# LoRA's weight splits in the slots' block, its slot products behind the route's; feature mix with scores in PSUM, values stored head-innermost, four value tiles behind the angles

## The edit

In feature_products the twelve value tiles are cut in two: eight before the norms' square root, four after the angles' products (TensorE) and after the copies of the turned heads (ScalarE). The values are stored with the head as the innermost index. In feature_mix the scores are reduced into PSUM, in two banks that only the transposes at the end use, and the multiply reads the values contiguously. In routed_lora the slot products move to the end of route's TensorE list, with a semaphore of their own for their weight; the splits of the weights move from route to lora_slots; the clearing of z moves to route; and in lora_slots the masked products go first, the weights of the choices last.

```diff
 def route(nc, k, tag, norm_tag, weight, bias, experts=8, loads=(), awaited=None,
-          pool_work=None, act_work=None, keep=None):
+          pool_work=None, act_work=None, pe_work=None, keep=None):
...
             last.then_inc(s.product, 1)
+            if pe_work is not None:
+                pe_work(pe)
...
+    EARLY = 8
...
-            for x in range(PRODUCT_TILES):
+            for x in range(EARLY):
                 made.product(pe, x, 0)
             pe.wait_ge(s.ready, 1)
             for turn in range(PAIRS + 1):
...
                 last.then_inc(s.feat, 1)
+            for x in range(EARLY, PRODUCT_TILES):
+                made.product(pe, x, 0)
 
         @block.scalar
         def _(act):
             for y in range(made.SLOTS):
                 made.load(act, y)
-            for x in range(PRODUCT_TILES):
+            for x in range(EARLY):
                 made.evict(act, x, PRODUCT_TILES)
             act.wait_ge(s.ssqm, 1)
             nc.scalar.activation(norm[:], ssqm[:], ACT.Sqrt).then_inc(s.norm, 1)
@@ -1633,6 +1638,8 @@
                 if p >= 2:
                     act.wait_ge(s.feat, p - 1)
                 nc.scalar.copy(rotT[:, p % 2, :], ps[:, p % 2, 0:3 * PT]).then_inc(s.copied, 1)
+            for x in range(EARLY, PRODUCT_TILES):
+                made.evict(act, x, PRODUCT_TILES)
             act.wait_ge(s.ready, 2)
             nc.scalar.activation(k.feat[:], near[:], ACT.Sin).then_inc(s.sined, 1)
             made.finish(act, PRODUCT_TILES)
...
-                nc.vector.tensor_tensor(k.vals[:, p, :], ps[0:PT, p, QKH * AD:], brow[:, QKH * AD:], ALU.add)\
+                nc.vector.tensor_tensor(k.vals[:, p, :].rearrange("q (d h) -> q h d", d=AD),
+                                        ps[0:PT, p, QKH * AD:].rearrange("q (h d) -> q h d", d=AD),
+                                        brow[:, QKH * AD:].rearrange("q (h d) -> q h d", d=AD), ALU.add)\
                     .then_inc(s.biased, 1)
...
-        score = sb(nc, ctx, "fm_score", [PT, 2, AH, AHKV])
...
+        score = ps[0:PT, 0:2, 0:AH * AHKV].rearrange("q s (h g) -> q s h g", h=AH)
...
                 nc.vector.tensor_tensor(prod2[:], score[:, p % 2].unsqueeze(2).broadcast_to([PT, AH, AD, AHKV]),
-                                        k.vals[:, p, :].rearrange("q (h d) -> q d h", d=AD).unsqueeze(1)
+                                        k.vals[:, p, :].rearrange("q (d h) -> q d h", d=AD).unsqueeze(1)
                                         .broadcast_to([PT, AH, AD, AHKV]), ALU.mult).then_inc(s.prod2, 1)
...
-def lora_slots(nc, k, a1):
+def lora_slots(nc, k, psv, z, s_product, split_high, split_low):
 
 
     ER = E1 * R1
     with ExitStack() as ctx:
         chosen = sb(nc, ctx, "ls_chosen", [PT, 2, PAIRS, E1])
-        z = sb(nc, ctx, "ls_z", [PT, 2, PAIRS, 128])
-        ps = pb(nc, ctx, "ls_ps", 1)
         pt = pb(nc, ctx, "ls_pt", 4)
-        s = sems(nc, ctx, "ls", "product onehot chosen weight scaled zeroed masked turned copied low summed")
+        s = sems(nc, ctx, "ls", "onehot chosen weight scaled masked turned copied low summed")
         block = ctx.enter_context(nc.Block())
-        psv = ps[0:PT, 0, :].rearrange("q (p n) -> q p n", p=PAIRS)
...
         @block.gpsimd
         def _(pool):
-            nc.gpsimd.memset(z[:], 0.0).then_inc(s.zeroed, 1)
+            split_low(pool)
 
         @block.tensor
         def _(pe):
-            for p in range(PAIRS):
-                for c in range(CC):
-                    last = nc.tensor.matmul(psv[:, p, :], k.xnT[:, c, p * PT:(p + 1) * PT], a1[:, c, :],
-                                            start=(c == 0), stop=(c == CC - 1))
-            last.then_inc(s.product, 1)
-
             for m in range(2):
                 for half in range(2):
                     pe.wait_ge(s.masked, 2 * PAIRS + 1 if m else PAIRS)
@@ -2380,6 +2380,7 @@
 
         @block.scalar
         def _(act):
...
+            split_high(act)
             for n in range(4):
                 act.wait_ge(s.turned, n + 1)
                 nc.scalar.copy(k.zs[:, 0, n // 2, (n % 2) * HALF:(n % 2 + 1) * HALF], pt[:, n, 0:HALF])\
@@ -2389,16 +2390,8 @@
...
             for m in range(2):
                 nc.vector.tensor_scalar(k.onehot[:, m], k.rank[:], float(m), None, ALU.is_equal).then_inc(s.onehot, 1)
-                dve.wait_ge(s.onehot, m + 1)
-                nc.vector.tensor_tensor(chosen[:, m], k.onehot[:, m], k.prob[:], ALU.mult).then_inc(s.chosen, 1)
-                dve.wait_ge(s.chosen, m + 1)
-                nc.vector.tensor_reduce(k.wchoice[:, m, :], chosen[:, m], AX.X, ALU.add).then_inc(s.weight, 1)
-
-                nc.vector.tensor_scalar_mul(k.onehotw[:, m], chosen[:, m], LSCALE).then_inc(s.scaled, 1)
-            dve.wait_ge(s.weight, 2)
-            nc.vector.tensor_tensor(k.wsum[:], k.wchoice[:, 0, :], k.wchoice[:, 1, :], ALU.add).then_inc(s.summed, 1)
-            dve.wait_ge(s.product, 1)
-            dve.wait_ge(s.zeroed, 1)
+            dve.wait_ge(s.onehot, 2)
+            dve.wait_ge(s_product, 1)
...
@@ -2413,6 +2406,14 @@
                 cols = slice((n % 2) * HALF, (n % 2 + 1) * HALF)
                 nc.vector.tensor_tensor(k.zs[:, 1, n // 2, cols], pt[:, n, 0:HALF], k.zs[:, 0, n // 2, cols],
                                         ALU.subtract).then_inc(s.low, 1)
+            for m in range(2):
+                nc.vector.tensor_tensor(chosen[:, m], k.onehot[:, m], k.prob[:], ALU.mult).then_inc(s.chosen, 1)
+                dve.wait_ge(s.chosen, m + 1)
+                nc.vector.tensor_reduce(k.wchoice[:, m, :], chosen[:, m], AX.X, ALU.add).then_inc(s.weight, 1)
+
+                nc.vector.tensor_scalar_mul(k.onehotw[:, m], chosen[:, m], LSCALE).then_inc(s.scaled, 1)
+            dve.wait_ge(s.weight, 2)
+            nc.vector.tensor_tensor(k.wsum[:], k.wchoice[:, 0, :], k.wchoice[:, 1, :], ALU.add).then_inc(s.summed, 1)
...
-        s = sems(nc, ctx, "rl", "loaded high low")
+        s = sems(nc, ctx, "rl", "a1_in loaded slot_product zeroed high low")
...
-        to_split = ((k.xs, k.xnT), (w1s, w1), (b1xs, b1x))
-
-        def high_parts(act):
-            for parts, src in to_split:
-                if src is w1:
-                    act.wait_ge(s.loaded, 16 * len(operands))
+        weights = ((w1s, w1), (b1xs, b1x))
+
+        def tokens_high(act):
+            nc.scalar.copy(k.xs[:, 0], k.xnT[:]).then_inc(s.high, 1)
+
+        def tokens_low(pool):
+            nc.gpsimd.memset(z[:], 0.0).then_inc(s.zeroed, 1)
+            pool.wait_ge(s.high, 1)
+            nc.gpsimd.tensor_tensor(k.xs[:, 1], k.xnT[:], k.xs[:, 0], ALU.subtract).then_inc(s.low, 1)
+
+        def weights_high(act):
+            for parts, src in weights:
                 nc.scalar.copy(parts[:, 0], src[:]).then_inc(s.high, 1)
 
-        def low_parts(pool):
-            for n, (parts, src) in enumerate(to_split):
-                pool.wait_ge(s.high, n + 1)
+        def weights_low(pool):
+            for n, (parts, src) in enumerate(weights):
+                pool.wait_ge(s.high, n + 2)
                 nc.gpsimd.tensor_tensor(parts[:, 1], src[:], parts[:, 0], ALU.subtract).then_inc(s.low, 1)
-            pool.wait_ge(s.low, len(to_split))
-
-
-        route(nc, k, "r1", "ln5", t["r1_w"], t["r1_b"], loads=[(dst[:], t[name], s.loaded) for dst, name in operands],
-              awaited=(s.loaded, 16 * len(operands)), pool_work=low_parts,
-              act_work=high_parts)
-        lora_slots(nc, k, a1)
+            pool.wait_ge(s.low, 1 + len(weights))
+
+        def slot_products(pe):
+            pe.wait_ge(s.a1_in, 16)
+            for p in range(PAIRS):
+                for c in range(CC):
+                    last = nc.tensor.matmul(psv[:, p, :], k.xnT[:, c, p * PT:(p + 1) * PT], a1[:, c, :],
+                                            start=(c == 0), stop=(c == CC - 1))
+            last.then_inc(s.slot_product, 1)
+
+        with ExitStack() as inner:
+            ps = pb(nc, inner, "ls_ps", 1)
+            psv = ps[0:PT, 0, :].rearrange("q (p n) -> q p n", p=PAIRS)
+            z = sb(nc, inner, "ls_z", [PT, 2, PAIRS, 128])
+            route(nc, k, "r1", "ln5", t["r1_w"], t["r1_b"],
+                  loads=[(dst[:], t[name], s.a1_in if name == "l_a1" else s.loaded) for dst, name in operands],
+                  awaited=(s.loaded, 16 * (len(operands) - 1)), pool_work=tokens_low, act_work=tokens_high,
+                  pe_work=slot_products)
+            lora_slots(nc, k, psv, z, s.slot_product, weights_high, weights_low)
         lora_mlp(nc, k, w1s, b1xs, b1, w2a2, b2x, b2)
```

## The program it belongs to

```
def _L1_attn_ref(...):                        # feature attention
    q = (x @ Wq.T + bq)  -> 16 heads of 16;  k, v: 8 heads of 16
    q, k = rotated by position
    def _softmax_kernel(x, R):
        x = x / jnp.maximum(norm(x), 1e-06)
        p = x @ R.T
        return concatenate([sin(p), cos(p)]) / sqrt(F)
    ...
    kv = einsum('bhsf,bhsd->bsfd', kp, v)     # per token, over the heads
    out = einsum('bhsf,bsfd->bhsd', qp, kv)
    return out.reshape(b, s, HID) @ Wo.T + bo # heads and tokens not swapped back

def _L1_ffn_ref(...):                         # LoRA experts, 8 of rank 8, the top 2
    probs = softmax(x @ W_r.T + b_r)
    w_topk, idx_topk = top_k(probs, 2)
    u1 = einsum('nd,erd->ner', x, A1)
    for k in range(2):
        oh = one_hot(idx_topk[:, k], E)
        z1 = (u1 * oh[:, :, None]).reshape(N, E * R)
        h = gelu(x @ W1.T + b1 + z1 @ B1_rf * SCALING)
        z2 = (einsum('nf,erf->ner', h, A2) * oh[:, :, None]).reshape(N, E * R)
        res = res + w_topk[:, k:k + 1] * (h @ W2.T + b2 + z2 @ B2_rf * SCALING)
```

## The kernel as it stood

| what | before |
|---|---|
| median of three runs | 3387.16 us (3377.94 to 3389.99) |
| profiled execution, its time | 3377.04 us |
| its span | 3374.9 us |
| mean granted TensorE clock | 0.938 |
| TensorE busy | 2965.1 us (88%) |
| VectorE busy | 1893.8 us (56%) |
| ScalarE busy | 1160.8 us (34%) |
| GpSimd busy | 1207.5 us (36%) |
| feature_products, first to last work | 1661.1 to 1735.2 us |
| feature_mix, first to last work | 1738.0 to 1832.0 us |
| route of routed_lora | 3210.1 to 3232.7 us |
| lora_slots | 3233.7 to 3245.9 us |

### One profiled run, no edit

The page is one execution under the profiler, slowest core; times in us unless marked ns, Lnnn a source line. Parts: engine busy times, 40 slices in busy tenths (PEclk is TensorE's granted clock), DMA queues, the critical chain, the costliest instruction groups (busy, mean ns, idle before and its releaser), DMA issues. The chain is left out here.

```text
span 3374.9 us, 44903 instructions
## 1 busy us (share of the span) xinstructions
PE 2965.1 (88%) x14908; PEld 2203.2 (65%) x14908; DVE 1893.8 (56%) x2952; ACT 1160.8 (34%) x1900; POOL 1207.5 (36%) x962
## 2 busy tenths in 40 slices
PE   6989998998989878859767859999999999999768
PEld 4548646653954564439433338888888888888665
DVE  5755865575666542222465537665656666666451
ACT  2232232223323221111122325555555545555330
POOL 1304232331423130023032446565655555554110
PEclk9899999999999989969878979999999999999979
DMA  1250043015003316668335221122212222221100
GB/s 41 69 147 8 13 122 95 14 55 149 20 21 111 106 57 279 269 226 302 135 112 177 84 101 62 62 83 62 77 63 71 74 65 72 72 77 44 38 39 11
DMA packets 256698, 311.13 MB, mean 92 GB/s; under 512 B 84560, under 2 KB 191008, under 8 KB 250672
## 3 DMA queue, kind: packets, MB, share of 16 engines
q1 hardware_dynamic: 195760, 193.44, 17.8%
q10 hardware_dynamic: 55920, 77.12, 7.1%
q0 software_dynamic: 4800, 37.63, 3.1%
HBM read 237.62 MB, written 73.29 MB: 92 GB/s over the span
## 5 line engine op out<-in xcount | busy, mean ns | idle before, releaser
L2248 POOL TENSOR_TENSOR gx_krms_sb<-gx_kmean_sb,minus_half_sb 125x4 f32<-125x4 f32 x192 | 193.8, 1009 | 439.8 <-DVE gx_kmean_sb L2295 439.8
L2116 PE MATMUL gx_ps_k<-ga_wk_sb,ga_piece_sb 128*125 128x512 f32 x1152 | 319.6, 416 | 7.6 <-PEq L1802 6.6
L2139 PE MATMUL gx_ps_s<-gx_khalf_sb,gx_qhalf_sb 128*112 128x500 f32 x1152 | 297.8, 404 | 28.5 <-issue 17.3
L2169 PE MATMUL gx_ps_o<-gx_pT_sb,gx_val_sb 125*128 125x224 f32 x1536 | 314.6, 355 | 0.1
L2309 DVE TENSOR_REDUCE gx_negmax_sb<-gx_ps_s 112x1 f32<-112x1500 f32 x128 | 220.2, 1720 | 155.2 <-PE gx_ps_s L2139 155.1
L2169 PEld LDWEIGHTS gx_ps_o<-gx_pT_sb,gx_val_sb 125*128 125x128 f32 x1536 | 280.7, 190 | 0.4 <-ACT gx_pT_sb L2195 0.3
L2139 PEld LDWEIGHTS gx_ps_s<-gx_khalf_sb,gx_qhalf_sb 128*112 128x112 f32 x1152 | 197.7, 178 | 82.4 <-issue 24.1
L2268 POOL TENSOR_TENSOR gx_khalf_sb<-gx_kT_sb,gx_khalf_sb 128x1500 fp32r<-128x1500 f32 x64 | 217.0, 3391 | 81.4 <-ACT gx_khalf_sb L2235 81.4
L2116 PEld LDWEIGHTS gx_ps_k<-ga_wk_sb,ga_piece_sb 128*125 128x125 f32 x1152 | 207.8, 190 | 46.8 <-issue 6.9
L473 PE MATMUL gv_psv<-gv_wv_sb,gv_vraw_sb 128*128 128x512 f32 x480 | 225.7, 618 | 14.2 <-ACT gv_vstage_sb L481 12.1
L2293 DVE TENSOR_REDUCE gx_kssq_sb<-gx_ksq_sb 125x4 f32<-125x512 f32 x192 | 131.6, 685 | 186.5 <-ACT gx_ksq_sb L2204 185.0
(11 more groups left out here) (324 smaller groups left out, 5778.7 us busy)
## 6 DMA issues: line engine op xcount, KB each, us to landing
gx_val_sb<-values_hbm SPq DMA_DIRECT2D x64, 768.0 KB, 4.7
values_hbm<-gv_vstage_sb ACTq DMA_DIRECT2D x120, 256.0 KB, 2.1
ca_kv_sb<-c_ctx SPq DMA_DIRECT2D x16, 1536.0 KB, 10.7
ca_kvT_sb<-c_ctxT SPq DMA_DIRECT2D x16, 1500.0 KB, 15.2
ga_raw_sb<-x_ctxT SPq DMA_DIRECT2D x48, 500.0 KB, 5.4
gv_vraw_sb<-c_pieces ACTq DMA_DIRECT2D x60, 256.0 KB, 2.7
values_hbm<-fm_vstage_sb ACTq DMA_DIRECT2D x44, 256.0 KB, 2.4
scratch_q<-gq_qT_sb SPq DMA_DIRECT2D x8, 896.0 KB, 3.6
```

Of the source, the lines that this page charges most:

```text
L2116: last = nc.tensor.matmul(ps_k[0:KT, tile % 2, :], piece[:, slot, a, c, lo:lo + KT], wk[:, b, c, :], start=((c, a, b) == terms[0]), stop=( ...
L2139: last = nc.tensor.matmul(ps_s[0:PT, b, 0:KS], qhalf[:, j, of_q, 2 * h:2 * h + 2, :], khalf[:, h // 2 % 2, of_k, b * KS:(b + 1) * KS], sta ...
L2169: last = nc.tensor.matmul(ps_o[:, 0, 0:2 * PT], val[0:KT, h // 2 % 2, x, :], pT[:, x], start=(x == 0), stop=(x == NKT - 1))
L2248: nc.gpsimd.tensor_tensor(krms[:, tile % 2], kmean[:, tile % 2], k.minus_half[0:KT, 0:4], ALU.pow)\
```

## Measured

The kernel now needs 0.54% less time.

The changed kernel takes 3371.04 us, the median of 12 runs (3356.61 to 3375.03); the kernel before takes 3388.9 us in the same session (12 runs, 3377.94 to 3396.77). The ratio is 0.9946, with a 95% interval of 0.9935 to 0.9956: 17.9 us less.

The account below looks back on a forecast made before the run. TensorE is busy for 88% of the span, but the order of small steps ending each block's last wait was taken to count. Savings of 5.8 + 1 + 11 + 1, about 19 us, gave 3368 us, range 3357 to 3379.

Parts of the forecast that it names:

- The square root behind twelve evictions: feature_products: with four fewer evictions ahead of ScalarE's square root, the reciprocal's 6.19 us wait shrinks; about 5.8 us saved.
- The mix: feature_mix: VectorE's multiply falls from 3.63 to about 2.3 us, 10 us hardly on the path; 0 to 3 us, 1 counted.
- The route: route: waits for the exponential and delays beside GpSimd's splits go, slot products follow route's products; block ends 11 us earlier.
- The slots: lora_slots: loses the 6.2 us wait, takes in 7 us of GpSimd splits that collide with plain subtractions; 1 us gained.
- The clock, as the way to the other side: Granted TensorE clock, 0.938, falls as idle stretches vanish; one point less costs some 30 us, so 3400 us; slower: chance 0.04.

Follow-up runs that it names:

- the LoRA part alone: Changes of route, lora_slots and routed_lora only, feature attention as before, against the kernel before: 3372.07 us against 3379.42, ratio 0.9972.
- the feature part alone: Four value tiles behind the angles, scores in PSUM, values head-innermost, LoRA as before, against the kernel before: 3375.75 us against 3379.42, ratio 0.9986.

## Afterwards

### Why the prediction was right

It said 3368 us, and 19 us gained: 5.8 in the first feature block, 1 in the mix, 11 in the route, 1 in the slots. The measured time is 3371.04 us, 17.9 us less than before (ratio 0.9946, 0.9935 to 0.9956). The main cause is LoRA's: its two blocks up to the last fell from 37.9 to 26.2 us, because VectorE's steps in the first of them no longer wait for an exponential behind the weight casts (7.1 us) nor run slowly beside GpSimd's splits of the weights (4.9 us). With the LoRA part alone the two blocks took 26.2 us too and the kernel 0.9972 (0.9960 to 0.9984) of its time before. The second cause is the square root of the norms, 6 us. With no change in the mix the blocks make 17.8 us. That this meets the measured 17.9 so closely is luck: the interval of the whole gain is 14.9 to 22.0 us, and the two parts timed alone in another session gave 7.4 us (LoRA, 5.4 to 13.5) and 3.7 us (feature attention, from nothing to 9.8). So it is the lengths of the blocks that carry the account, and not the kernel's time. The gain is also only just over the 0.5% to which the prediction gave a chance of 0.55; the interval lies on both sides of that mark.

- **The square root behind twelve evictions (5.8 us said).** Right: feature_products took 74.1 and 74.8 us in two runs with the old order and 68.3 to 68.6 in three with the new: the whole change, the feature part alone, and the whole change with the slot products put back to the slots' block. The idle time in front of the reciprocal went from 6.19 to 0.43 us. ScalarE, free and its function table loaded, now waited another 1.12 us for its input, so a further tile moved back would find nothing to gain there.
- **The mix (VectorE gains 10 us, the block 0 to 3).** Right that it stays hidden, and shown: with 12 of 44 value tiles left out, the mix takes 84.4 us with the old multiply and 71.8 us with the new one. With all 44 the row of value tiles ends the block, and VectorE's 12.6 us become idle time. The 1 us in the sum didn't show: the block took 94.0 and 98.6 us in the old form and 93.9, 96.0 and 96.9 in the new, and that scatter is larger than the term. VectorE gained 12.6 us and not 10, since besides the shorter multiply (2.29 against 3.63 us, eight times) the first one, which had taken 5.59 us, took 2.29 as well. In both forms ScalarE's list puts a wait for the last store, 2.12 us, ahead of the scaled copy that ends the block; the other order was not tried.
- **The route (11 us said).** Mechanism right, 10.4 measured (23.6 to 13.2 us from its first product to the next block's). The exponential left its place behind the weight casts (the sum behind it idle for 0.32 us, not 7.45), and VectorE's instructions were no longer held beside GpSimd's split: the probabilities 0.22 us, the comparison behind them 0.69, against 3.03 and 2.73. That is 7.1 and 4.9 us on VectorE, 1.6 us more than the block gained: the slot products now end it, 0.75 us after VectorE, and the route's own products took 0.8 us longer. No run parts the exponential's place from the split's. The Trainium skill, on the page "SBUF — State Buffer" under "Who interferes with whom", says that a VectorE instruction with two inputs in SBUF contends with a GpSimd instruction that reads SBUF, and under "Summary: rules for kernel authors" that the second one to issue is blocked in full until the first finishes. The trace agrees: the probabilities took 3.03 us, until GpSimd's 4.50 us split was over, and 0.22 us without it. The products at the end took 6.21 us as foreseen, but the route's own took 6.11 in place of 5.31, so the block ended 0.6 us later than said. That was the clock and not the change: over those products it was 0.50 where it had been 0.59, and with LoRA as before and twelve value tiles fewer in the mix they took 6.12 us at 0.50 too.
- **The slots (1 us said).** 1.4 us measured (14.35 to 13.0). The collision foreseen came: the plain subtraction of two SBUF operands took 4.45 us in place of 0.69, until GpSimd's first split was through. The masked products, with one operand in PSUM, and the subtractions out of PSUM ran at their usual 2.19 and 0.6 us beside the same splits (the masked products beside one wholly only where the slot products were put back). What the prediction had too simple is the 6.2 us wait for the slot products as something that is lost: with the products put back to the head of the slots' block the two blocks took 26.8 us, 0.6 more, and 1.8 more from the logits on, where both runs had the same clock. That is far less than 6.2, because the wait then covers the split which else holds VectorE.
- **The clock, as the way to the other side.** It didn't fall: 0.940 in the profiled execution against 0.938, and 0.937 to 0.944 in the 12 runs. The rows speak against the reason given, that fewer idle stretches lower it: in the kernel before it was 0.50 from the logits to lora_mlp, where TensorE worked for 9.7 of 32.5 us, and 0.96 over the 126 us behind, where it worked for 114.5.

### What to carry to other kernels

A faster instruction is worth what the wait that ends the block lets through: ask which engine's row ends it, and cut that row to see whether the gain appears. Cheap work that others wait for (an exponential, a square root) belongs ahead of bulk work in an engine's list, and bulk work behind it, where the engine would idle. Before a wait is taken away, look what else fills the same time: where the slot products' wait of 6.0 us and GpSimd's split of the weights lay on top of each other, removing the wait gained 1.8 us, because it exposed the split. And before two runs of a short block are compared, look at the clock in it: 32 small matmuls took 4.91 us in one run and 6.11 us in another, with a mean granted clock of 0.64 and 0.50.

### What the runs showed of the hardware

Traffic on one queue held up stores on another: the 16 stores of the mixed heads and their reload (1.8 MB, in 64-byte rows on the way out) ran beside the value tiles' stores of 256 KB. 18 of ScalarE's waits for a free staging buffer were ended by a tile's store, 33.0 us in all; the longest, 5.32 us, began 2 us after the reload was issued. Without that traffic there was no such wait, the median landing of a tile's store fell from 2.3 to 2.0 us, and the block was some 7 us shorter. Whether the small rows, the reload or the bytes alone do it was not parted.

GpSimd's products in the mix took 7.98 us each beside the old multiply and 4.5 us beside the new. The new one reads its scores from PSUM, and the old one had both operands in SBUF; the 3.5 us saved match the old multiply's 3.63 us, as if GpSimd had stood still for the length of it; that the operands' place is the reason is argued and not tried by itself. Which part of the multiply's own gain comes from the scores in PSUM and which from the values stored head-innermost was not tried, since none of it reaches the end of the block.
